# Down products of the second batch moved behind those of the first for four experts, and the two batches' query chains taken apart up to attention 1

### Which function is being tuned?

```python
# layer 0, experts: 8 experts, the two largest logits kept
w  = softmax(masked top-2 logits)
eh = silu(einsum('td,edh->teh', t, ew1) + eb1)      # up,   t = layernorm(x)
eo = einsum('teh,ehd->ted', eh, ew2) + eb2          # down
x  = x + t + einsum('te,ted->td', w, eo)
# layer 1, attention over the context: 16 heads of 8, queries and keys turned by position
q = layernorm(x) @ Wq.T + bq;  scores = rope(q) . rope(k) * 8**-0.5
x = x + softmax(scores) v @ Wo.T + bo
# layer 1, experts: 16 experts for q, k, v and the output, single-head attention of 128 x 128
```

### Which lines change?

For experts 4 to 7 the down product and the weighted addition of batch 1 come behind those of batch 0, each into a bank of its own (`Y_LATE`). The residual of the biases is added batch by batch. Batch 0 goes on to its moments, transposition, query projection and scores, with batch 1's down products, additions and moments between these steps; batch 1's transposition and projection follow batch 0's scores. VectorE's `q_spun` of batch 1 now stands inside `attention(1)`, between `maxima` and `queries2` of batch 0. Two filler products of TensorE are gone. GpSimd makes two low weight parts later (`LOWS`), and ScalarE two high parts between the two copies of the transposed rows. TensorE's program of `attention` is as before. The semaphores `y_r`, `sum_r` and `based_r` become one for each batch (their declarations are left out here).

```diff
-LOWS = (4, 4, 8, 8)
+LOWS = (4, 4, 6, 10)
+LATE = 4
...
+    Y_LATE = (U[2], U[0], U[1], Y[0])
...
-        home = U[2] if b == B - 1 and e == E0 - 1 else Y[e % YRING]
+        home = Y_LATE[e - LATE] if b and e >= LATE else Y[e % YRING]
...
             def attention(layer):                      # VectorE
                 n, p = layer * B, 2 * layer + 1
                 maxima(n)
+                if layer:
+                    q_spun(n + 1)
                 queries2(n)
                 maxima(n + 1)
                 queries2(n + 1)
...
+            def weighted(b, e):
+
+                dve.wait_ge(y_r[b if e >= LATE else B - 1], e + 1)
+                if e == 0:
+                    dve.wait_ge(kept_r, b + 1)
+                else:
+                    dve.wait_ge(sum_r[b], e)
+                dve.scalar_tensor_tensor(x[:, b, :], y_of(b, e), ex[:, b, e:e + 1], x[:, b, :], ALU.mult, ALU.add).then_inc(sum_r[b], 1)
+
+            def add_base(b, e):
+
+                dve.wait_ge(eb2_r, 1)
+                dve.wait_ge(sum_r[b], e + 1)
+                dve.tensor_tensor(x[:, b, :], M[1][:, b * D:(b + 1) * D], x[:, b, :], ALU.add).then_inc(based_r[b], 1)
+                dve.wait_ge(based_r[b], 1)
...
-            for e in range(E0):
-                weighted(e)
-                if 2 < e < 3 + len(HIGHS_DVE[1]):
-                    high(HIGHS_DVE[1][e - 3])
-                if e == E0 - 3:
-                    dve.wait_ge(eb2_r, 1)
-                    dve.wait_ge(sum_r, B * (e + 1))
-                    dve.tensor_tensor(x[:], M[1][:, 0:B * D].rearrange("p (b d) -> p b d", d=D), x[:], ALU.add).then_inc(based_r, 1)
-                    dve.wait_ge(based_r, 1)
-
-            for b in range(B):
-                normed(2 * B + b)
+            for e in range(LATE):
+                for b in range(B):
+                    weighted(b, e)
+                if e > 1:
+                    high(HIGHS_DVE[1][e - 2])
+            weighted(0, 4)
+            high(HIGHS_DVE[1][2])
+            weighted(0, 5)
+            add_base(0, 5)
+            weighted(0, 6)
+            weighted(0, 7)
+            dve.wait_ge(sum_r[0], E0)
+            moments(2 * B)
+            weighted(1, 4)
+            add_base(1, 4)
+            normed(2 * B)
+            for e in range(5, E0):
+                weighted(1, e)
+            dve.wait_ge(sum_r[1], E0)
+            moments(2 * B + 1)
             dve.wait_ge(sig_exp, 1)
             link(dve.tensor_scalar(sig[:], sig[:], 1.0, None, ALU.add))
             dve.reciprocal(sig[:], sig[:]).then_inc(sig_set, 1)
-            for b in range(B):
-                q_spun(B + b)
+            q_spun(B)
+            normed(2 * B + 1)
             attention(1)
...
-            for b in range(B):                         # ScalarE
-                tT_copy(2, b)
-            attention(1, HIGHS_ACT[3:5])
+            tT_copy(2, 0)
+            for c in HIGHS_ACT[3][:2]:
+                high(c)
+            tT_copy(2, 1)
+            attention(1, (HIGHS_ACT[3][2:], HIGHS_ACT[4]))
...
-            def down(e):                               # TensorE
+            def down(b, e):
...
-                if e >= YRING:
-                    pe.wait_ge(sum_r, B * (e - YRING + 1))
-                for b in range(B):
-                    for c in range(HC):
-                        mm = pe.matmul(y_of(b, e), hid[e % HRING][:, c, b * S:(b + 1) * S], ew2[:, e, c, :],
-                                       start=c == 0, stop=c == HC - 1)
-                    if e == E0 - 1 or b == B - 1:
-                        mm.then_inc(y_r, 1)
+                if b and e >= LATE:
+                    if e < E0 - 1:
+                        pe.wait_ge(hid_r, HC * (e + 2))
+                    else:
+                        pe.wait_ge(sum_r[0], E0 - 1)
+                elif e >= YRING:
+                    for v in range(B):
+                        pe.wait_ge(sum_r[v], min(e - YRING + 1, (E0, LATE)[v]))
+                for c in range(HC):
+                    mm = pe.matmul(y_of(b, e), hid[e % HRING][:, c, b * S:(b + 1) * S], ew2[:, e, c, :],
+                                   start=c == 0, stop=c == HC - 1)
+                mm.then_inc(y_r[b], 1)
...
                 if e >= LAG:
-                    down(e - LAG)
+                    down(0, e - LAG)
+                if LAG <= e < LATE + LAG:
+                    down(1, e - LAG)
...
-            for b in range(B):
-                bias_q(b)
-            keep_clock(1, U[0])
-            pe.wait_ge(based_r, 1)
-            pe.wait_ge(sum_r, B * E0)
+            bias_q(0)
+            for e in range(LATE, E0 - 1):
+                down(1, e)
+            pe.wait_ge(based_r[0], 1)
+            pe.wait_ge(based_r[1], 1)
             turn_t(2, 0)
-            keep_clock(1, U[0])
+            down(1, E0 - 1)
+            project_q(B)
+            bias_q(1)
+            scores(B).then_inc(s_r, 1)
+            pe.wait_ge(sum_r[1], E0)
             turn_t(2, 1)
-            for b in range(B):
-                project_q(B + b)
-            scores(B).then_inc(s_r, 1)
-            pe.wait_ge(q1_r, B + 2)
+            project_q(B + 1)
             attention(1)
```

More of the change, by code:

```diff
@@ L237, in build @@
     pvc_r = [sem("pv_copied0"), sem("pv_copied1")]
-    (kept_r, up1_r, silu1_r, lg_r, top_r, pow_r, w_r, up_r, hid_r, y_r, sum_r, wturn_r, wT_r, eb2_r, based_r) = map(sem, (
+    (kept_r, up1_r, silu1_r, lg_r, top_r, pow_r, w_r, up_r, hid_r, wturn_r, wT_r, eb2_r) = map(sem, (
         "x_kept", "router_up", "router_silu", "logits", "gap_set", "gap_exp", "shares_set", "up", "hidden",
-        "down", "weighted", "shares_turned", "shares_copied", "bias_product", "residual_based"))
+        "shares_turned", "shares_copied", "bias_product"))
+    y_r, sum_r, based_r = ([sem(f"{n}{b}") for b in range(B)] for n in ("down", "weighted", "residual_based"))
     (lg1_r, lgc_r, rn_r, d_r, ex_r, w1_r, mm_r, aside_r, scaled_r, add_r, sadd_r, acc_r) = map(sem, (
@@ L592, in mark_two @@
                 link.on(dve.tensor_scalar(sel[:, :, 0:E], marked[:, :, 0:E], BIG, None, ALU.is_equal))
-            def weighted(e):
-                for b in range(B):
[L597 to L606, removed]
+            def weighted(b, e):
[10 more added lines that the diff above has]
+                dve.wait_ge(based_r[b], 1)
             r0 = [v[:, :, 0:E0] for v in (lg, ex, sel, tmp)]
@@ L874, in hidden @@
                 if e >= HRING:
-                    act.wait_ge(y_r, e - HRING + 1)
+                    act.wait_ge(y_r[B - 1], e - HRING + 1)
                 for c in range(HC):
@@ L1237, in _ @@
                     mm.then_inc(eb2_r, 1)
-            for b in range(B):
-                bias_q(b)
-            keep_clock(1, U[0])
-            pe.wait_ge(based_r, 1)
-            pe.wait_ge(sum_r, B * E0)
-            turn_t(2, 0)
-            keep_clock(1, U[0])
+            bias_q(0)
[3 more added lines that the diff above has]
+            pe.wait_ge(based_r[1], 1)
+            turn_t(2, 0)
+            down(1, E0 - 1)
[3 more added lines that the diff above has]
+            pe.wait_ge(sum_r[1], E0)
             turn_t(2, 1)
-            for b in range(B):
-                project_q(B + b)
-            scores(B).then_inc(s_r, 1)
-            pe.wait_ge(q1_r, B + 2)
+            project_q(B + 1)
             attention(1)
```

### Where does the old version spend its time?

The page is one execution under the profiler, slowest core; times in us unless marked ns, Lnnn a source line. Parts: engine busy times, 40 slices in busy tenths (PEclk is TensorE's granted clock), DMA queues, the critical chain, the costliest instruction groups (busy, mean ns, idle before and its releaser), DMA issues.

```text
span 105.2 us, 2441 instructions; the slowest of 8 cores (103.5 to 105.2 us)
## 1 busy us (share of the span) xinstructions
PE 89.5 (85%) x862; PEld 70.7 (67%) x862; DVE 71.2 (68%) x208; ACT 53.8 (51%) x136; POOL 60.4 (57%) x106
## 2 busy tenths in 40 slices
PE   5999996998969699999886699789992899899860
PEld 1599653762658699996864266279982798788850
DVE  4752886327616826787588732678999869999892
ACT  4124627664497776592740756136642134656640
POOL 7981497002589998449999600483288036272780
PEclk9999999999999999999999999999999579999999
DMA  2989999997100000000000000000000000000000
GB/s 95 147 213 382 412 241 280 333 386 296 83 16 0 0 0 6 0 0 0 6 0 0 0 6 0 0 0 0 0 6 3 0 0 0 0 0 6 0 25 25
DMA packets 2765, 7.80 MB, mean 74 GB/s; under 512 B 313, under 2 KB 1473, under 8 KB 2626
## 3 DMA queue, kind: packets, MB, share of 16 engines
q1 hardware_dynamic: 2610, 7.52, 23.2%
q10 hardware_dynamic: 144, 0.13, 0.4%
HBM read 7.52 MB, written 0.13 MB: 73 GB/s over the span
## 4 chain that ended last, share of the span: by engine, by line
PE 49%; DVE 32%; issue 8%; ACT 7%; POOL 2%; DVEq 0%; POOLq 0%; ACTq 0%
DVE neg_max L487 6%; PE banks L1202 6%; PE banks L1055 5%; PE banks L81 4%; PE banks L83 3%; PE banks L82 3%; PE banks L1039 3%; PE banks L1084 3%; PE banks L1046 3%; PE banks L981 3%; PE banks L998 2%; DVE qkv L704 2%; DVE q L494 2%; PE banks L1020 2%; DVE pv L704 2%
## 5 line engine op out<-in xcount | busy, mean ns | idle before, releaser
L346 POOL TENSOR_TENSOR proj_qkv_low<-proj_qkv,proj_qkv_high 128x384 fp32r<-128x384 f32 x16 | 15.6, 1005 | 4.8 <-ACT proj_qkv_high L785 4.8
L81 PE MATMUL banks<-proj_qkv_high,tT_high 128*128 128x256 f32 (+1 forms) x40 | 13.7, 342 | 2.6 <-DVE qkv L704 2.5
L824 ACT ACTIVATE probs<-banks 128x512 f32<-128x512 f32 x16 | 8.3, 602 | 9.2 <-PE banks L1055 9.2
L82 PE MATMUL banks<-proj_qkv_low,tT_high 128*128 128x256 f32 (+1 forms) x40 | 12.6, 316 | 0.0
L83 PE MATMUL banks<-proj_qkv_high,tT_low 128*128 128x256 f32 (+1 forms) x40 | 12.6, 316 | 0.0
L487 DVE TENSOR_REDUCE neg_max<-banks 128x16 f32<-128x2048 f32 x4 | 9.2, 2288 | 2.7 <-PE banks L1055 2.7
L81 PEld LDWEIGHTS banks<-proj_qkv_high,tT_high 128*128 128x128 f32 x40 | 8.3, 206 | 3.5 <-DVE qkv L704 3.0
L915 ACT ACTIVATE scaled<-banks,ex 128x384 f32<-128x384 f32 (+1 forms) x11 | 5.9, 532 | 8.2 <-PE banks L83 8.2
L981 PE MATMUL banks<-warm 128*128 128x512 bf16 x24 | 8.3, 421 | 1.1 <-POOL warm L357 1.1
L1202 PE MATMUL banks<-ew,hidden 128*128 128x128 f32 x64 | 8.3, 277 | 0.9 <-ACT vaug L800 0.9
L1202 PEld LDWEIGHTS banks<-ew,hidden 128*128 128x128 f32 x64 | 7.7, 191 | 1.1 <-issue 1.0
(11 more groups left out here) (209 smaller groups left out, 250.3 us busy)
## 6 DMA issues: line engine op xcount, KB each, us to landing
proj_qkv<-in_proj_qkv SPq DMA_DIRECT2D x4, 768.0 KB, 14.4
ew<-in_ew SPq DMA_DIRECT2D x4, 512.0 KB, 7.3
proj_o<-in_proj_o SPq DMA_DIRECT2D x1, 1024.0 KB, 19.9
attn<-in_attn SPq DMA_DIRECT2D x1, 384.0 KB, 8.2
attn<-in_attn SPq DMA_DIRECT2D x2, 128.0 KB, 3.3
rows<-in_rows SPq DMA_DIRECT2D x1, 140.0 KB, 6.8
x_res<-in_x ACTq DMA_DIRECT2D x1, 128.0 KB, 2.4
ctx<-in_ctxT SPq DMA_DIRECT2D x1, 128.0 KB, 2.2
```

Source lines behind the costliest of these rows:

```text
L81: pe.matmul(out, ah, bh, start=first, stop=False)
L82: pe.matmul(out, ah, bl, start=False, stop=False)
L346: pool.tensor_tensor(l, whole, f32(h), ALU.subtract).then_inc(w_low, 1)
L824: act.activation(probs[b][:, j], G[b][:, j, :].rearrange("p (q s) -> p q s", s=S), ACT.Exp, scale=SCALE).then_inc(exp_r, 1)
```

### What were the times without the change?

| | |
|---|---|
| time, median of 3 runs | 107.21 us (107.13 to 107.25) |
| the profiled execution | 107.04 us, of which span 105.2 us on the slowest core |
| spans of the 8 cores | 103.5 to 105.2 us |
| busy: TensorE, VectorE, GpSimd, ScalarE | 85%, 68%, 57%, 51% of the span |
| chain that ended last | TensorE 49%, VectorE 32%, issue 8%, ScalarE 7%, GpSimd 2% |
| largest line of that chain | VectorE's row maxima (neg_max L487), 6% |

### Faster or slower?

Change in run time: +1.5%.

The changed kernel takes 109.0 us (median of 4 runs, 108.45 to 110.77) against 107.23 us; the ratio is 1.015, 95% interval 1.0107 to 1.0193, so it is 1.6 us (1.1 to 2.1) slower. In some runs of most kernels here, that of 110.77 us among them, one or two cores take some 2 us longer than the rest, for a reason that no run shows; medians of all runs contain such runs, and the ratios leave out those more than 1.5% above the fastest.

A forecast was written before the change was run, and what follows sets the result against it. The prediction took one chain, from down products through scores to batch 0's row maxima, to bound the kernel: 0.9 us gained ahead of the maxima, 2.15 lost behind, net 1.25 slower, 108.5 us, range 107.8 to 109.1.

The forecast's parts named there:

- Batch 0's last down product ends near 45.8 us, as the last expert's hidden rows end only at 45.70.: End of the last expert's down products: batch 0's last one ends near 45.8 us, some 1.2 us earlier than before.
- The gain ahead of the maxima is 0.9 us.: Chain up to batch 0's first maxima: its scores come at 51.2 instead of 52.13 us, about 0.9 us gained.
- The loss behind them is 2.15 us.: Batch 0's first maxima to queries2: about 2.55 us through q_spun, scores, zeros and transposition instead of 0.41, 2.15 us more.
- The strongest way not to be slower: Batch 0's scores start near 50.0 us by TensorE's work alone; gain 2.1 us cancels the loss, 107.3 us; same 0.05.
- These scores need a q_spun that starts only behind the maxima.: Attention 1: batch 1's scores, ahead of turning batch 0's maxima, need a q_spun (about 0.69 us) started after those maxima.
- Longer idle time of TensorE could lower its granted clock.: TensorE with two fillers gone: longer idle time could lower its granted clock; no size or chance of its own given.

### Why the kernel became slower, and where the prediction held

The main cause is order. The change puts batch 1's transposition and query projection behind batch 0's scores on TensorE, so that its q_spun on VectorE comes only behind batch 0's first maxima; and TensorE still makes batch 1's scores and zero products ahead of turning those maxima. Two chains that ran side by side before now run in a row. On cores with a full clock queries2 starts 4.80 us behind the start of the first maxima instead of 2.71: 2.09 us lost. The staggering brings the first maxima 0.71 us forward (52.53 instead of 53.24 us on core 1; 0.68 on all cores, counted from the hidden rows of the last expert but one). The net, 1.38 us at queries2 of batch 0, runs through to the end of that core: its span grew by 1.2 us. The time grew by 1.6 us (ratio 1.015, 1.0107 to 1.0193); a part of the rest is put down to the clock below, less surely.

The runs show it from both sides. With the maxima turned ahead of batch 1's scores, and filler products in TensorE's waits to hold the clock, the changed kernel took 107.48 to 107.81 us in five of ten runs, a ratio of 1.0032 (0.9993 to 1.0071); with fillers alone, the order left as it was, 108.21 to 108.62 us in eight of ten, a ratio of 1.0145 (1.0098 to 1.0193). What the change does besides, as with the weight parts of GpSimd and ScalarE, was not run by itself; the ratio of 1.0032 leaves little net cost for it.

TensorE does not take the transposition first, although the maxima end at 54.8 us and it starts only at 57.02. The Trainium skill, "TensorE: Matmul & The Clock Gate", section "Step-by-step: what each phase is for", says that matmuls stay in program order and only weight loads are pulled ahead; the trace agrees, as that transposition began 2.2 us behind its data and right behind the zero products.

The prediction of 108.5 us set a loss of 2.15 us behind the first maxima against a gain of 0.9 ahead of them. Both are there, and the loss is the larger. Point by point:

- *Batch 0's last down product ends near 45.8 us, as the last expert's hidden rows end only at 45.70.* The number came out, 45.86 us on the slowest core, partly by luck. The product ended 0.78 us behind those rows, which leaves no room between 45.70 and 45.8. But the rows themselves, which the prediction held fixed, ended at 45.08 (0.17 us of the difference is a shift between the two cores compared): a down product of batch 1 no longer stands ahead of the last up product on TensorE, and the last hidden rows start 2.07 to 2.09 us behind those of the expert before instead of 2.52 to 2.54, on every core.
- *The gain ahead of the maxima is 0.9 us.* Too large: 0.71 us on core 1, 0.68 when the cores' shifts are taken out. TensorE's transposition of batch 0 waits 0.42 us for VectorE's normalization, which stands there behind two additions of batch 1 although its last other input was ready 0.59 us before it began. The prediction named these additions, but gave no sum for its 0.9 from which the missing 0.2 could be told. Batch 0's normalization ahead of them could win up to 0.4 us, an estimate from that wait; no run tried it.
- *The loss behind them is 2.15 us.* Right: 2.09 us, by q_spun, scores, zeros and transposition in a row. Two sizes were off and cancel in part: the chain holds 0.54 us of zero products against 0.45 forecast, for which no row was given, and 0.12 of the transposition against 0.34; the scores took 1.17.
- *The strongest way not to be slower: VectorE never holds TensorE up, and scores of batch 0 start at 50.0 us by TensorE's work alone.* It did not come about: they started at 51.16 to 51.80 us over the eight cores, at 51.29 on core 1. The terms that the prediction names, with half the bias product, add up to 49.0; 50.0 needs the whole of it. The whole is right, as batch 1's half (0.89 us) stands ahead of batch 0's scores too. The rest is TensorE's wait for the last hidden rows (0.57 us), its wait for VectorE's normalization (0.42) and a transposition (0.30), which the sum left out. So VectorE did hold TensorE up.
- *These scores need a q_spun that starts only behind the maxima.* True, but told as if the place of q_spun were the choice. With q_spun put back ahead of the maxima the kernel took 108.92 us (ratio 1.0108), as TensorE had batch 1's queries projected only about 54.3 us. The place of the projection decides.
- *Longer idle time of TensorE could lower its granted clock.* It did, on one core of eight in the profiled run: 0.76 of full between 53 and 60 us, 0.98 us longer to queries2; with filler products in these waits no core's clock fell there in the profiled run. The prediction named it and left it out of the sum. Its part in the time is told less surely than the order's. Of three runs of the changed kernel, the one in which no core's mean clock was below 0.976 took 108.45 us, the two in which one core was at 0.968 took 108.81 and 109.18. In the profiled one (108.81) the core that lost its clock had a span of 106.9 us, but another, with a full clock there, 106.7. With the maxima turned first, without fillers, it shows more clearly: 107.78 to 108.05 us in three runs without a core at 0.968, 108.51 to 108.91 in four with one. The order alone, with the clock held by fillers, took 108.21 to 108.62 us in eight of ten runs, 1.0 to 1.4 more than before, as forecast.

### What carries over to other kernels?

One queue that is not staggered with the rest can undo the staggering of two chains, as TensorE's did here: look, on each in-order engine, for work of the second chain that still stands ahead of the first chain's next step. If moving one instruction only exchanges one wait for another, as q_spun did (a wait of 1.91 us behind the maxima became one of 2.79 ahead of them), look at what feeds it: here the projection that TensorE made late. Where a wait of TensorE grows, reckon the stage behind it at the lower clock for at least one core, as the slowest core sets the time.

### What was unexpected of the hardware?

The granted clock fell after waits that were short and looked the same on all cores. In the changed kernel TensorE waited 0.37 and 1.22 us there on core 7, which lost its clock, and 0.37 and 1.23 us on core 1, which didn't. With the maxima turned first the waits were 0.37, 0.63 and 0.27 us, and core 0 lost it, core 1 with the same waits not. With q_spun moved alone in the kernel before, and a wait of 3.01 us, all eight did in the profiled run. With fillers in the waits none of eight did. No run shows what tells the cores apart. The Trainium skill, "TensorE: Matmul & The Clock Gate", section "What's actually happening", has the clock either at half rate or full; the traces agree as far as they can tell, since two filler or zero products of 512 columns took 0.61 us on core 1 and 1.03 in such a stretch on core 7, and three 0.81 and 1.49, so that a further one costs 0.20 and 0.46 us, about twice. Scores that lie only partly in such a stretch took 1.59 to 2.02 us instead of 1.17.
